# Where the second norm's transposes stand: inside the up projection, or beside the next input's

## The edit

In the steps that have both a tile i-2 and a tile i+1, TensorE transposes the second norm's result after all four chunks of the up projection and just ahead of the next input, where it stood after the second chunk. ScalarE copies the high part after its second count of the step, where it stood before it, and VectorE computes the low part after it has moved the threshold for the second time. The first two and the last three steps keep their order.

```diff
--- before.py
+++ after.py
@@ -459,10 +459,10 @@
                     xT_high(i + 1)
                 if is_second(i):
                     mT_high(0)
+                if has(0):
+                    count(1)
                 if has(-2) and not is_tail(i):
                     x2T_high()
-                if has(0):
-                    count(1)
                 if is_first(i):
                     down_high(0)
                 if has(1) and not ramp(i):
@@ -780,9 +780,9 @@
                         xT_low(i + 1)
                     if is_second(i):
                         mT_low(0)
+                    move_threshold(1)
                     if has(-2):
                         x2T_low(i - 2)
-                    move_threshold(1)
                     if not ramp(i):
                         xT_low(i + 1)
                     if has(-1) and not is_second(i):
@@ -913,7 +913,7 @@
                     pe.wait_ge(product_ready, TILES)
                 if has(0):
                     up(1)
-                if has(-2) and not is_tail(i) and not ends(i):
+                if has(-2) and is_last(i):
                     transpose_second_norm()
                 if is_last(i):
                     keep_clock(15)
@@ -927,6 +927,8 @@
                     up(3).then_inc(up_done, 1)
                 if is_second(i):
                     flag(i - 1)
+                if has(-2) and has(1):
+                    transpose_second_norm()
                 if has(1):
 
                     if first:
```

## The program it belongs to

```python
def attn(x, w_gate, w_up, w_down):
    s = silu(einsum('bsh,ih->bsi', x, w_gate))
    k = int(0.5 * I)                       # I = 1376
    _, idx = top_k(-abs(s), k)             # the k smallest magnitudes of each row
    s = s with s[row, idx] = 0.0
    s = s * einsum('bsh,ih->bsi', x, w_up)
    return einsum('bsi,hi->bsh', s, w_down)

def ffn(x, weight, weight_scale):          # one scale for each 128x128 block
    return einsum('bsi,oi->bso', x, weight_dequant(weight, weight_scale))

x = x + layernorm(attn(layernorm(x), w_gate, w_up, w_down))
x = x + layernorm(ffn(layernorm(x), weight, weight_scale))
```

## Where the time went without the edit

| what | value |
|---|---|
| median of the measured times | 499.37 us |
| profiled execution, span | 497.9 us |
| TensorE (PE) busy | 464.0 us, 93% of the span |
| VectorE (DVE) busy | 362.4 us, 73% |
| ScalarE (ACT) busy | 273.9 us, 55% |
| GpSimd (POOL) busy | 109.7 us, 22% |
| TensorE's share of the chain that ended last | 61% |
| mean granted TensorE clock | 0.977 of full speed |
| waits of the second norm's transposes (ps_lin, L826) for VectorE's x_hat | 3 times, 6.8 us together, the longest 6.2 us |

### One profiled run, no edit

One profiled execution on the slowest core, in us unless ns is written; L12 is line 12 of the kernel. 1 busy time (PEld: TensorE's weight loads), 2 busy tenths in 40 slices (PEclk: granted clock), 3 DMA queues, 4 the chain that ended last, 5 costly groups with the idle time before them and its releaser, 6 DMA issues.

```text
span 497.9 us, 7168 instructions
## 1 busy us (share of the span) xinstructions
PE 464.0 (93%) x2272; PEld 384.2 (77%) x2272; DVE 362.4 (73%) x893; ACT 273.9 (55%) x377; POOL 109.7 (22%) x164
## 2 busy tenths in 40 slices
PE   7985495999999999999999999999999999999784
PEld 5874384888888888888888888888888888887563
DVE  6749678585968778685868778685868677676863
ACT  5786463737466473837466473737366573767200
POOL 1048305021222212021212222021212222010032
PEclk9999597999999999999999999999999999999998
DMA  8940000010100101010100101010100101010011
GB/s 344 392 157 5 16 2 0 1 64 2 64 2 21 44 0 63 0 63 0 63 0 21 42 0 63 0 63 0 63 0 21 42 0 44 1 43 1 1 43 42
DMA packets 10229, 22.34 MB, mean 45 GB/s; under 512 B 1152, under 2 KB 1152, under 8 KB 10208
## 3 DMA queue, kind: packets, MB, share of 16 engines
q1 hardware_dynamic: 10208, 22.10, 12.4%
HBM read 17.90 MB, written 4.19 MB: 44 GB/s over the span
## 4 chain that ended last, share of the span: by engine, by line
PE 61%; issue 20%; POOL 7%; DVE 5%; ACT 4%; POOLq 2%; DVEq 1%
PE ps_up L818 6%; PE ps_up L819 6%; PE ps_up L821 6%; PE ps_gate L818 5%; PE ps_gate L819 5%; PE ps_gate L821 5%; PE ps_down L818 5%; PE ps_down L819 5%; PE ps_down L821 5%; ACT signs L414 3%; PE ps_gate L943 3%; PE ps_lin L821 2%; PE ps_lin L819 2%; PE ps_lin L818 2%; POOLq L313 2%
## 5 line engine op out<-in xcount | busy, mean ns | idle before, releaser
L414 ACT ACTIVATE signs<-mag,thr 128x1383 int8<-128x1383 f32 x112 | 162.6, 1452 | 74.5 <-DVE thr L614 41.5
L818 PE MATMUL ps_up<-up_hi,xT_hi 128*128 128x512 f32 (+1 forms) x192 | 74.3, 387 | 0.0
L818 PE MATMUL ps_gate<-gate_hi,xT_hi 128*128 128x512 f32 (+1 forms) x192 | 71.1, 370 | 1.5 <-DVE xT_lo L518 1.5
L437 ACT ACTIVATE gated<-ps_gate 128x1376 f32<-128x1376 f32 x16 | 21.1, 1321 | 93.4 <-PE ps_gate L821 93.4
L819 PE MATMUL ps_up<-up_lo,xT_hi 128*128 128x512 f32 (+1 forms) x192 | 71.4, 373 | 0.0
L819 PE MATMUL ps_gate<-gate_lo,xT_hi 128*128 128x512 f32 (+1 forms) x192 | 70.6, 369 | 0.0
L818 PE MATMUL ps_down<-down_hi,mT_hi 128*128 128x512 f32 (+1 forms) x165 | 66.1, 401 | 0.9 <-DVE mT_lo L518 0.8
L819 PE MATMUL ps_down<-down_lo,mT_hi 128*128 128x512 f32 (+1 forms) x165 | 65.6, 398 | 0.0
L821 PE MATMUL ps_down<-down_hi,mT_lo 128*128 128x512 f32 (+1 forms) x165 | 65.5, 397 | 0.0
L610 DVE TENSOR_SCALAR moves<-signed 128x1 int32<-128x1 f32 x96 | 20.4, 213 | 43.5 <-ACT signs L414 42.7
L821 PE MATMUL ps_up<-up_hi,xT_lo 128*128 128x512 f32 (+1 forms) x192 | 50.1, 369 | 0.0
(11 more groups left out here) (105 smaller groups left out, 831.1 us busy)
## 6 DMA issues: line engine op xcount, KB each, us to landing
x_in<-x_dram SPq DMA_DIRECT2D x16, 256.0 KB, 2.7
x_res<-x_dram SPq DMA_DIRECT2D x16, 256.0 KB, 2.6
out_dram<-x_res SPq DMA_DIRECT2D x16, 256.0 KB, 2.0
weights_low<-w_gate_t_dram SPq DMA_DIRECT2D x4, 688.0 KB, 6.0
weights_low<-w_up_t_dram SPq DMA_DIRECT2D x4, 688.0 KB, 11.0
weights_low<-w_down_t_dram SPq DMA_DIRECT2D x5, 512.0 KB, 14.9
weights_low<-w_lin_t_dram SPq DMA_DIRECT2D x1, 1024.0 KB, 12.4
weights_low<-w_down_t_dram SPq DMA_DIRECT2D x1, 192.0 KB, 12.7
```

The source lines that it names most:

```text
L414: nc.scalar.activation(signs[:, :], mag[:, b, 0:INNER + PADS], ACT.Sign, bias=thr[:, :], scale=-1.0, accum_out=signed[:, :]).then_inc(coun ...
L437: nc.scalar.activation(gated[:, b, :], ps_gate[:, 0:INNER], ACT.Silu).then_inc(silu_ready, 1)
L818: nc.tensor.matmul(dst, lhs_hi, rhs_hi, start=first, stop=False)
```

## A guess before measuring

The prediction took TensorE to bound the steady loop, without a gap between up projection and linear layer. From 499.4 us it took 2.0 at the third tile and 0.8 over 13 tiles: 496.6 us, range 494.8 to 498.2.

## On the chip

Change in run time: -0.24%.

The changed kernel took 498.40 us (median of 20 runs, 496.52 to 499.17) against 499.51 us before (20 runs, 498.02 to 500.59). The ratio is 0.9976, with an interval of 0.9966 to 0.9986: faster by about 1.1 us, where 2.8 us were forecast, and just above the range given.

What follows compares the result with a forecast made beforehand.

Steps and rivals of the forecast that it cites:

- what the third tile's wait hides: Third tile's up projection: last two chunks run in TensorE's 6.17 us wait; linear layer starts at about 91.0, not 93.04.
- the 2.0 us of the earlier start: Third tile: linear layer starts 2.0 us earlier, called the certain gain and subtracted whole from the kernel's time.
- no gain for a better clock: Third tile: TensorE still pauses there, so nothing was added to the gain for its clock.
- 0.8 us from small gains over 13 tiles: Over 13 tiles: some save small waits for x_hat, others may wait about 0.1 us; 0.8 us gained in sum.
- two small waits: Waits for x_hat in the table besides the longest, 0.6 us together, which some tiles might save.
- the tie in the steady steps: Steady loop, transposes to linear layer: copies' way 1.96 us against TensorE's own 2.00 us; some tiles may wait about 0.1 us.
- The fear that did not come: Each tile's linear layer waits 0.5 us for the copies, 13 times: 6.5 us paid against 2.0, 503.9 us; slower: chance 0.05.

## Looking back

### Why the prediction was right in direction and wrong in size

The forecast was 496.6 us, with a range of 494.8 to 498.2; it came out at 498.40 us, just above the range, a ratio of 0.9976 (0.9966 to 0.9986). The direction held.

**The main cause.** In the third tile's step, TensorE starts the linear layer 1.92 us earlier in the new order (91.12 us in place of 93.04), but then runs it at half clock. Between 91.1 and 95.5 us its granted clock was 0.61 of full speed, with products every 0.43 us in place of 0.23, and the layer took 4.41 us. With unread matmuls put into both waits ahead of it, the clock stayed full, the layer took 2.87 us, and the down projection, which follows the layer, started 1.54 us earlier after x_hat's end (8.25 us in place of 9.79); that kernel took 497.47 us against 499.83 before, a ratio of 0.9957 (0.9941 to 0.9973). Its interval overlaps that of the changed kernel, so it is the traces that show the loss: 1.54 of the 1.92 us were given back to the clock. The Trainium skill ("TensorE: Matmul & The Clock Gate", What's actually happening) says that TensorE's clock is throttled by default and that activity releases it; the traces agree in so far as the added activity held the clock at 1.00. That it fell with TensorE at work, about 0.8 us into the layer, does not follow from that sentence.

**Right: what the third tile's wait hides, and what then binds.** The prediction let the last two chunks of the up projection run inside TensorE's wait of 6.17 us for x_hat and then followed ScalarE's second count and the two copies of the transposed result. It put the copies from 89.70 us and the linear layer at 91.0; they came at 89.66 and 91.12.

**Wrong: the step from that start to the end of the kernel.** The prediction carried the 2.0 us of the earlier start into its sum whole and said only that it kept no gain for a better clock. It put the clock's loss behind the new waits at nothing, where 1.54 us were lost. The slow products were in sight in the old order: from 85.8 to about 89 us TensorE ran part of the up projection at half clock. The new order did not do away with the half clock; it moved it from the up projection to the linear layer. Ahead of its fall lay two waits of 2.52 and 2.56 us, with about 2.5 us of transposes between them.

**How much of the change is its order and how much is clock.** With unread matmuls in the waits of either order, so that the clock held, the stretch from x_hat's end to the down projection takes 8.71 us in the old one and 8.25 in the new one: 0.46 us. The half clock adds 1.54 us to the new order. To the old one it added 1.43 us in the profile that was read, and 2.80 us in another profile with the old order in that step (11.51 us), where the slow products lasted 6 us after x_hat and not 3. So most of the earlier start, too, was clock: the 93.04 us that it was measured against were late by the old order's own half clock. From x_hat's end to the layer it takes 7.26 us in the old order, 5.85 with the clock held there, and 5.38 in the new order. The one pair of profiles explains 10.14 - 9.79 = 0.35 us there and 0.21 us later, 0.56 of the 1.1 us measured. That the rest is the old order's varying loss would fit the second profile of it, but it is not shown, and the runs hint that the smaller loss is the commoner one: of 29 runs of the kernel before, 17 have a mean granted clock of 0.977 or more, as the profile with the loss of 1.43 us (0.977), and 7 have 0.975 or less, as that with 2.80 us (0.975). Other stretches of the run enter that mean too.

**Wrong: 0.8 us from small gains over 13 tiles.** The prediction counted on small waits for x_hat that the later steps would save. The later steps gave about 0.2 us. From the down projection in the third tile's step to the end of the span, the three profiles with the old order in the later steps take 401.90 to 401.98 us; the four with the new order, 401.73 to 401.79. Of the two small waits that it named, 0.6 us together, only one could go: 0.24 us in the fifth tile's step, which the new order saves. The other, 0.38 us, lies in one of the last three steps, which keep their order, and it is still there. Between the third tile's step and that one TensorE has no other idle time in either order. The kernel with the new order in the later steps alone took 499.60 us against 499.50, a ratio of 0.9998 (0.9983 to 1.0014); with the new order in the third tile's step alone it took 497.93 us against 499.50, a ratio of 0.9966 (0.9948 to 0.9985).

**Right: the tie in the steady steps.** The prediction held the way of the two copies and TensorE's own way to the linear layer to be about equal, with a wait of about 0.1 us in some tiles. In a later step of the changed kernel the way from the masked tile's transposes to the linear layer takes 1.23 us, and 1.12 before; it is won back elsewhere in the step, for two steps take 55.80 us in both.

**The fear that did not come.** That each later tile would wait 0.5 us for the second copies, for 503.9 us in all, is ruled out by the same numbers: the later steps lost nothing.

### What to carry to other kernels

A wait of TensorE that is cut into shorter ones is not yet a wait without cost: look at the granted clock before and behind it, and price the first products after it at both levels. Where a wait can't be removed, work that nobody reads, put into the wait, can be worth as much as a new order: 52 such matmuls in the old order gave a ratio of 0.9966, the new order 0.9976. When runs of one kernel differ by more than the change is worth, compare profiles from the event that the change acts on, and not from the start of the span; and take a second profile before a stretch at half clock is put into a sum.

### What the runs showed of the hardware that was not expected

- The clock fell late, and not at the same place. In the changed kernel it was 1.00 in both waits and during the transposes between them, and fell about 0.8 us into the linear layer, with TensorE at work. With the second wait filled and the first one open, it fell during the transposes behind the first wait, of which the masked tile's took 2.61 us in place of 1.42, and was full again from 91.1 us on. The instructions ahead of that were the same in both kernels.
- The length of the half-clock stretch varies. Two profiles with the same old order and waits of 6.17 and 6.19 us had slow products for about 3 and about 6 us after x_hat. The Trainium skill ("TensorE: Matmul & The Clock Gate", What's actually happening) notes, of the start of a kernel, that the number of slow matmuls differs between runs of one kernel; these two profiles show such a spread inside a kernel.
- VectorE's x_hat took 4.71 to 4.78 us in the third tile's step, and 0.55 us in the steady loop. GpSimd's low part of the linear weights ran beside it for 4.57 us in the changed kernel, and both ended within 0.3 us of each other. The Trainium skill ("GPSIMD Engine Reference", Key points) says that the two engines share their interfaces to SBUF and contend when VectorE runs in a 2-port mode or reads two inputs from SBUF. The overlap would fit that, but no run here shows x_hat's mode, and none moved that operation of GpSimd, so it was not tested as the cause.
